# Second layer of a graph network: one tile of every second chunk fetched row by row by SP and ScalarE

## What was changed

In turns 0, 2, ... 122 GpSimd leaves out the last tile. Its 128 rows come into a space of their own (`rows_far`) by 128 transfers of one row each, and VectorE copies them into `rows_x` before the last group of `pair`. For turn 0 one gather ahead of the loop does it; for the others SP begins 80 of the transfers (40 and 40) and ScalarE 48 (16, 8, 8, 16), spread over the two turns ahead. Each loads the node numbers of its rows into a row of `source_ids`, takes them into registers eight at a time, and issues a transfer at the loaded address.

```diff
--- before.py
+++ after.py
@@ -340,6 +340,10 @@
         at_type = sb("at_type", [R, 2, SE], BF16)
         key_rows = sb("key_rows", [P, 2, SE], BF16)
         u_window = sb("u_window", [P, 2, 3 * M1], BF16)
+        rows_far = sq_space[:, 0:F]
+        source_ids = sq_space[0:1, F:F + P].bitcast(I32)
+        BY_SP, BY_ACT = (40, 40), (16, 8, 8, 16)
+        FROM_ACT, LONE = sum(BY_SP), TS - 1
         idx = sb("idx", [P, 2, TS], U32)
         rows_x = sb("rows_x", [P, 2, TS, M1])
         pair = sb("pair", [P, TS, M1])
@@ -381,6 +385,8 @@
         s_got = [sem(f"gathered_{g}") for g in range(NG)]
         s_put = [sem(f"scattered_{c}") for c in range(GT)]
         s_lastput = [sem(f"last_scattered{c}") for c in range(GT)]
+        s_sp_rows, s_act_rows, s_ids = s_put[0:2], s_put[2], s_put[3:5]
+        s_lone, s_lone0 = s_lastput[0:2]
         s_dve = sem("dve_edge_steps")
         s_chk0 = sem("check_edges_set")
         s_chk = sem("check_loaded")
@@ -489,6 +495,8 @@
         s_res = sem("result_ready")
         s_fin = sem("result_stored")
 
+        src_all = src.rearrange("(s c) -> s c", c=SE)
+
         block = ctx.enter_context(nc.Block())
         NW_DMAS = 6
 
@@ -501,6 +509,23 @@
         def count_from_one(eng, *sems):
             for s in sems:
                 eng.sem_inc(s, ONE)
+
+        def fetched(i):
+
+            return i.b == 0 and (i.whole is not None or i.n == 2 * PAIRS)
+
+        def ids_of(i, a, e):
+
+            return src_all[i.ds(), LONE * P + a:LONE * P + e]
+
+        def single_rows(eng, kind, a, n, done):
+
+            for r in range(a, a + n, 8):
+                loaded = nc.values_load_multi_w_load_instructions(
+                    source_ids[0:1, r:r + 8], engines=[kind], min_val=0, max_val=N - 1,
+                    skip_runtime_bounds_check_because="edge sources are node numbers, as for the gathers of whole tiles")[1]
+                for j, node in enumerate(loaded):
+                    eng.dma_start(rows_far[r + j:r + j + 1, :], h1_dram[bass.ds(node, 1), :]).then_inc(done, 16)
 
         def of_batch(k, q):
 
@@ -705,10 +730,21 @@
                     sp.wait_ge(s_ud, 16)
                     turn_loads(Turn(0))
                     turn_loads(Turn(1))
+                    count_from_one(sp, *s_sp_rows)
+                    sp.wait_ge(s_h1d, 16)
+                    sp.sem_inc(s_sgate, 1)
                     with sp.Fori(0, PAIRS) as k:
-                        for b in range(2):
-                            turn_loads(Turn(k, b + 2))
-                            turn_store(Turn(k, b))
+                        sp.dma_start(source_ids[:, 0:FROM_ACT], ids_of(Turn(k, 2), 0, FROM_ACT)).then_inc(s_ids[0], 16)
+                        turn_loads(Turn(k, 2))
+                        sp.wait_ge(s_ids[0], Turn(k, 0).pairs(16))
+                        sp.sem_inc(s_sgate, 1)
+                        sp.wait_ge(s_lone, Turn(k, 0).pairs(1))
+                        sp.sem_inc(s_sgate, 1)
+                        single_rows(sp, mybir.EngineType.SP, 0, BY_SP[0], s_sp_rows[0])
+                        turn_store(Turn(k, 0))
+                        turn_loads(Turn(k, 3))
+                        single_rows(sp, mybir.EngineType.SP, BY_SP[0], BY_SP[1], s_sp_rows[1])
+                        turn_store(Turn(k, 1))
                     for i in range(2 * PAIRS, S):
                         if i + 2 < S:
                             turn_loads(Turn(i + 2))
@@ -831,6 +867,8 @@
                 pool.sem_inc(s_gate, 1)
                 for p, (a, e) in enumerate(GROUPS):
                     for t in range(a, e):
+                        if t == LONE and fetched(i):
+                            continue
                         nc.gpsimd.indirect_dma_start(
                             rows_x[:, i.b, t, 0:F], None, h1_dram,
                             bass.IndirectOffsetOnAxis(ap=idx[:, i.b, t:t + 1], axis=0)).then_inc(s_gotx[i.b][p], 16)
@@ -859,7 +897,12 @@
                 nc.gpsimd.memset(wblock[:], 0.0).then_inc(s_wz, 1)
                 nc.gpsimd.memset(step_sel[:], 0.0).then_inc(s_wz, 1)
                 nc.gpsimd.memset(win_sb[:], 0.0).then_inc(s_wz, 1)
+                pool.wait_ge(s_idxr, 1)
+                pool.sem_inc(s_gate, 1)
                 pool.wait_ge(s_h1d, 16)
+                pool.sem_inc(s_gate, 1)
+                nc.gpsimd.indirect_dma_start(rows_far, None, h1_dram,
+                                             bass.IndirectOffsetOnAxis(ap=idx[:, 0, LONE:TS], axis=0)).then_inc(s_lone0, 16)
                 with pool.Fori(0, PAIRS) as k:
                     for b in range(2):
                         gather_turn(Turn(k, b))
@@ -1056,11 +1099,22 @@
                 list_turn(Turn(i), *(Turn(i + n) if i + n < S else None for n in (1, 2)))
             dst_copy(Turn(S))
 
-            def turn(i):
+            def lone_rows(n):
+
+                single_rows(act, mybir.EngineType.Activation, FROM_ACT + sum(BY_ACT[0:n]), BY_ACT[n], s_act_rows)
+
+            def turn(i, ahead=False):
 
                 act.wait_ge(s_scored, i + 1)
                 act.sem_inc(s_agate, 1)
                 nc.scalar.activation(att[:, 1, :], att[:, 0, :], ACT.Tanh, scale=float(F) ** -0.5).then_inc(s_atted, 1)
+                if ahead and i.b == 0:
+                    act.wait_ge(s_ids[1], i.pairs(16))
+                    act.sem_inc(s_agate, 1)
+                    act.wait_ge(s_lone, i.pairs(1))
+                    act.sem_inc(s_agate, 1)
+                if ahead:
+                    lone_rows(3 * i.b)
 
                 act.wait_ge(s_st2, i + ONE)
                 for q, (c, n) in enumerate(((0, 4), (4, KD - 4))):
@@ -1069,6 +1123,8 @@
                     ins = nc.scalar.copy(z_sb[:, :, c:c + n, :].rearrange("p b c d -> p c b d"),
                                          z_ps[q][:, 0:n * ZC].rearrange("p (c b d) -> p c b d", c=n, b=KB))
                 ins.then_inc(s_zsb, 1)
+                if ahead and i.b == 0:
+                    lone_rows(1)
 
                 act.wait_ge(s_place, i + ONE)
                 act.wait_ge(s_st2, i + (1 + ONE))
@@ -1079,6 +1135,8 @@
                 act.wait_ge(s_place, i + (1 + ONE))
                 act.sem_inc(s_agate, 1)
                 nc.scalar.copy(win_sb[:, i.b, :], win_ps).then_inc(s_wcopied, 1)
+                if ahead and i.b == 0:
+                    lone_rows(2)
 
             act.wait_ge(s_flag, 1)
             unfit = act.value_load(flag[0:1, 0:1], min_val=0, max_val=4 * P)
@@ -1132,9 +1190,13 @@
                         act.wait_ge(s_um, g - 1)
                     act.sem_inc(s_agate, 1)
                     nc.scalar.copy(h_turned[0:n, g % 2, :], turned2[g % 2][0:n, 0:P]).then_inc(s_htc, 1)
+                count_from_one(act, s_act_rows)
+                act.wait_ge(s_h1d, 16)
+                act.sem_inc(s_agate, 1)
                 with act.Fori(0, PAIRS) as k:
+                    act.dma_start(source_ids[:, FROM_ACT:P], ids_of(Turn(k, 2), FROM_ACT, P)).then_inc(s_ids[1], 16)
                     for b in range(2):
-                        turn(Turn(k, b))
+                        turn(Turn(k, b), ahead=True)
                 for i in range(2 * PAIRS, S):
                     turn(Turn(i))
             with act.Else():
@@ -1802,7 +1864,16 @@
 
                 dve.wait_ge(s_uv, i + 3)
                 for p, (a, e) in enumerate(GROUPS):
-                    dve.wait_ge(s_gotx[i.b][p], i.pairs(16 * (e - a)))
+                    lone = fetched(i) and e == TS
+                    if i.b == 0 and e == TS and not fetched(i):
+                        dve.wait_ge(s_gotx[0][p], i.pairs(16 * (e - a - 1)) + 16)
+                    else:
+                        dve.wait_ge(s_gotx[i.b][p], i.pairs(16 * (e - a - lone)))
+                    if lone:
+                        for n, done in zip((*BY_SP, sum(BY_ACT)), (*s_sp_rows, s_act_rows)):
+                            dve.wait_ge(done, i.pairs(16 * n) + (ONE - 16 * n))
+                        nc.vector.tensor_copy(rows_x[:, 0, LONE, 0:F], rows_far).then_inc(s_lone, 1)
+                        dve.wait_ge(s_lone, i.pairs(1))
                     step(nc.vector.tensor_tensor(pair[:, a:e, :], rows_x[:, i.b, a:e, :], of_group(p, a, e, 0, M1), ALU.mult))
                 dve.wait_ge(s_chain, chain.value())
                 nc.vector.tensor_reduce(att[:, 0, :], pair[:], AX_X, ALU.add).then_inc(s_scored, 1)
@@ -1950,6 +2021,7 @@
                 parts.done(nc.vector.tensor_tensor(u_parts[:, :, 2 * M1:3 * M1], u_wide[:], u_parts[:, :, M1:2 * M1], ALU.subtract))
                 dve.sem_inc(s_u3, 1)
                 dve.wait_ge(s_wz, 4)
+                dve.wait_ge(s_lone0, 16)
                 one_hots(Turn(0))
                 with dve.Fori(0, PAIRS) as k:
                     for b in range(2):
```

## The program it belongs to

```python
h = jnp.maximum(_layernorm(x, axis=-1), 0.0)
x = x + _L0_gnn_ref(h, edge_weight, edge_index)      # first layer: a weighted Laplacian
h = jnp.maximum(_layernorm(x, axis=-1), 0.0)
# second layer
x = h[src]                                           # a row of 32 floats for each edge
y = h[dst]
msg = jnp.einsum('eb,ebo->eo', w_comp[etype], jnp.einsum('ei,bio->ebo', x, weight))
a = jnp.tanh(jax.nn.relu(jnp.sum((x @ A1_w.T + A1_b) * (y @ A2_w.T + A2_b + rel_emb[etype]), axis=-1) / scale))
nei = jax.ops.segment_sum(a[:, None] * msg, dst, num_segments=N)
curr = h[src[last_e]] @ self_loop_weight             # last_e: the last edge into a node
h_new = jnp.where((in_deg > 0)[:, None], nei + curr, jnp.zeros_like(nei))
```

## Where the time went without the edit

| what | before |
|---|---|
| time, median of 3 (lowest, highest) | 6364.41 us (6361.51, 6367.4) |
| time of the profiled execution, its span | 6368.02 us, 6366.0 us |
| granted TensorE clock, mean | 0.766 |
| busy over the span: PE, VectorE, ScalarE, GpSimd | 67%, 68%, 24%, 47% |
| the gathers of the second layer (L834), all on GpSimd | 3125, 2982.3 us busy, 1000.4 us idle ahead of them |
| their share of the chain that ended last | 43% |

### One profiled run, no edit

How to read it: one execution, slowest core, us unless ns; L and a number is a source line. 1 busy time by engine, 2 the same in 40 slices (tenths; PEclk the granted TensorE clock), 3 DMA queues, 4 the chain that set the end, 5 groups by cost and what they waited for, 6 DMA issues and landing times.

```text
span 6366.0 us, 157320 instructions
## 1 busy us (share of the span) xinstructions
PE 4262.4 (67%) x60498; PEld 3146.1 (49%) x60498; DVE 4358.6 (68%) x6046; ACT 1532.1 (24%) x6647; POOL 2987.7 (47%) x3143
## 2 busy tenths in 40 slices
PE   4777767888888866666666666666666666666665
PEld 3666656666666644444444444444444444444443
DVE  7999999999999985555555555555555555555554
ACT  3333326666666640000000000000000000000000
POOL 0000000000000007777777777777777777777775
PEclk8889889999999986666666666666666666666666
DMA  4000002233332321000000000000000000000001
GB/s 99 5 5 5 5 26 102 108 108 108 109 108 108 108 90 29 14 14 14 14 14 14 15 14 14 14 14 14 14 14 14 14 14 14 14 14 14 15 14 32
DMA packets 217937, 236.96 MB, mean 37 GB/s; under 512 B 138170, under 2 KB 188219, under 8 KB 216369
## 3 DMA queue, kind: packets, MB, share of 16 engines
q1 hardware_dynamic: 117891, 184.96, 9.0%
q0 software_dynamic: 100000, 51.40, 5.5%
HBM read 218.16 MB, written 17.95 MB: 37 GB/s over the span
## 4 chain that ended last, share of the span: by engine, by line
POOL 43%; issue 29%; DVE 24%; PE 2%; DMA 1%; DVEq 1%; SPq 0%; POOLq 0%; ACT 0%; ACTq 0%
POOL rows_x L834 43%; DVE node_hot L1760 8%; DVE hot_space L1623 5%; DVE value L1751 2%; DVE value L1744 2%; DVE at_slot L1737 2%; DVE sq_space L1744 1%; DVE sq_space L1629 1%; DVE sq_space L1751 1%; DVE rank_now L1640 0%; DMA selectors<-in_edge_type_dram 0%; PE bank L1375 0%; DVE ranks_of L1635 0%; DVE coef_at L1828 0%; PE bank L1311 0%
## 5 line engine op out<-in xcount | busy, mean ns | idle before, releaser
L834 POOL DMA_INDIRECT rows_x<-h,idx x3125 | 2982.3, 954 | 1000.4 <-issue 990.1
L1311 PE MATMUL bank<-key_rows,ident 125*128 125x512 bf16 x1750 | 918.1, 551 | 690.8 <-DVE at_dst L1784 580.3
L1806 DVE TENSOR_TENSOR pair<-rows_x,bank 128x330 f32<-128x330 f32 x375 | 165.2, 442 | 1764.4 <-PE bank L1325 932.3
L858 POOL MEMSET rows_x<- 128x50 f32 x1 | 0.2, 188 | 2337.6 <-DMA lap_rows<-lap_out 2337.6
L1760 DVE TENSOR_TENSOR node_hot<-node_no,node_now 128x2436 bf16<-128x2436 bf16 (+1 forms) x648 | 1017.4, 1573 | 0.0
L1311 PEld LDWEIGHTS bank<-key_rows,ident 125*128 (+1 forms) x1750 | 220.0, 131 | 1379.8 <-DVE at_dst L1784 929.2
L1338 PE MATMUL bank<-coef_at,rows_x 128*32 128x119 f32 x6250 | 368.5, 404 | 711.9 <-DVE coef_at L1828 711.9
L1338 PEld LDWEIGHTS bank<-coef_at,rows_x 128*32 128x32 f32 x6250 | 317.3, 171 | 734.4 <-issue 731.6
L1069 ACT COPY z_sb<-bank 128x476 f32<-128x476 f32 x250 | 134.7, 539 | 2035.4 <-PE bank L1338 2035.0
L1284 PE MATMUL bank<-node_hot,value 128*99 128x348 bf16 x2988 | 521.7, 315 | 152.9 <-DVE node_hot L1760 152.9
L1784 DVE TENSOR_SCALAR at_type<-bank,part 86x512 bf16<-86x512 f32 x875 | 559.3, 684 | 83.1 <-PE bank L1311 61.1
(11 more groups left out here) (199 smaller groups left out, 5655.6 us busy)
## 6 DMA issues: line engine op xcount, KB each, us to landing
at_slot<-slot_rows SPq DMA_DIRECT2D x180, 672.0 KB, 3.9
rows_x<-h,idx POOLq DMA_INDIRECT x3125, 2.4
at_slot<-slot_rows SPq DMA_DIRECT2D x36, 640.0 KB, 3.8
h<-hn SPq DMA_DIRECT2D x2, 1568.0 KB, 7.0
u_window<-u_parts SPq DMA_DIRECT2D x125, 24.8 KB, 1.7
windows<-h_parts SPq DMA_DIRECT2D x125, 24.0 KB, 1.7
u_parts<-u_parts_sb SPq DMA_DIRECT2D x1, 2425.5 KB, 7.7
h_parts<-windows SPq DMA_DIRECT2D x1, 2352.0 KB, 7.4
```

Source lines behind the costliest of these rows:

```text
L834: nc.gpsimd.indirect_dma_start(rows_x[:, i.b, t, 0:F], None, h1_dram, bass.IndirectOffsetOnAxis(ap=idx[:, i.b, t:t + 1], axis=0)).then_inc ...
L1311: nc.tensor.matmul(spread_ps[n % 2][0:rows, 0:e - a], ident16[0:S, i.ds()].broadcast_to([S, rows]), key_rows[0:S, q, a:e], start=True, sto ...
```

## Forecast, written ahead of the run

The prediction took GpSimd's gathers, 43% of the span, to bound the second layer. From 6364 us it took 77 us and allowed 1 to 3 us for the start: 6290 us, range 6280 to 6345 us.

## On the chip

The kernel now needs 1.3% less time.

The changed kernel took 6280.89 us (median of 4; 6278.15 to 6282.15), the kernel before 6362.96 us on the same chip: a ratio of 0.987 (95% interval 0.9853 to 0.9887), 82 us less.

A forecast was written before the change was run, and what follows sets the result against it.

The forecast's parts named there:

- GpSimd bounds the layer: Second layer: GpSimd never waits for another engine, idling only 0.30 us of issue before each gather; 43% of the span.
- 77 us less, 61 x 1.256 us: GpSimd's gathers: one fewer in 62 chunks, one added ahead of the loop, at 1.256 us each, 77 us less.
- The rows come for nothing: Single-row transfers on SP and ScalarE: hidden within some 62 us per pair of chunks, at 0.45 to 0.6 us a row.
- the limit: SP's second forty rows: about 27 us before VectorE wants them, so up to 0.68 us a row is hidden.
- The way to the other side: SP comes too late and sets the pace: SP's second forty rows at about 0.8 us each land some 5 us late per pair: 6560 us; chance of slower 0.17.
- VectorE's loop has 7 us to spare in each chunk: Second layer: VectorE waits 1.29 and 5.77 us for gathered rows, so about 7 us per chunk can absorb its added work.
- The 1 to 3 us for the start: Start of the changed kernel: a cost of 1 to 3 us, set against the 77 us saved.

## Looking back

### Why the prediction was right in direction, and where it was off

**The cause.** The kernel became 82 us faster mainly because GpSimd, which sets the pace of the second layer, has 61 gathers fewer to begin, at 0.94 us busy and 0.30 us of issue each, 76 us in all. Shown by giving them back: with every transfer and copy of the change kept but all 25 tiles gathered, the kernel took 6359.74 us against 6372.83 us of the kernel before on that chip, a ratio of 0.998 against 0.987 with the change. That is 71 us of the 82 (53 to 88 by the ends of the intervals); between the traces of these two kernels, GpSimd's busy and idle time differ by 81 us for 62 gathers. Most of the rest, by the traces, is a shorter hold of gathers, described below.

**GpSimd bounds the layer.** Right: but for 10 to 13 us of waiting for TensorE, its only idle time within the loop is issue before and after, and it is 43% of the chain in both.

**77 us less, 61 x 1.256 us.** Right for what it names, but the sum missed a term. Forecast were 74 us in all, 82 came. Before, in 120 of 125 turns a gather began shortly after VectorE's comparison `place`, which reads two operands from SBUF, and was held by it: 0.1 to 0.4 us longer than 0.94 us, 25 us in sum, by the timeline of all turns. The change delays VectorE in every second turn: from the end of a chunk's last gather to `place` it is 12.87 us there, 12.44 us before. Some 0.22 us of that are the new copy, the rest stands in front of the copy, where VectorE works out how many single rows it must wait for. In those turns the gather has begun by the time `place` starts and is not held; 61 turns with a held gather remain, 11 us in sum. These 14 us are the most of the 15.4 us of GpSimd's busy time that the missing gathers do not explain. That they came as a gain is luck: with the transfers left out and those waits on constants, `place` came 12.68 us after the last gather, and 113 turns had a held gather, 35 us in sum. That `place` holds them is shown: with one of its inputs read from PSUM, the accumulators' memory, the kernel before took 6351.09 us instead of 6373.01 us on one chip, and GpSimd was busy 2970.5 us, against 2987.7 us in the trace of before.

**The rows come for nothing.** Right. SP's price was put at 0.45 to 0.6 us a row, and it was 0.496 us; the limit was put at 0.68 us, and the second forty rows were issued 8 us before VectorE's copy. In 62 turns the copy waited for single rows once, for 2.3 us. GpSimd's gathers that were not held took 0.944 us before and beside the transfers. With the transfers left out the kernel was no faster, 6303.56 us (ratio 0.989), though its gathers were held longer; with the hold shortened by PSUM as well it took 6280.97 us (ratio 0.985). ScalarE's rows lay in its idle time as said: 7.15 us for sixteen, ahead of a copy that still waited 15.36 us for TensorE.

**The way to the other side: SP comes too late and sets the pace.** It did not happen at forty rows twice a pair, and it is real: with all 128 rows on SP a pair of turns took 76.15 us instead of 61.3 us, and the kernel 7184.11 us.

**VectorE's loop has 7 us to spare in each chunk.** Wrong in size, without harm to the time here. The wait for rows was read as slack, but TensorE's spreading of keys ran in the same microseconds. With only 15 tiles gathered, the wait for rows went and 3.69 us of waiting for TensorE came in its place: 5921.35 us, about 3.6 us a turn gained, not 7.

**The 1 to 3 us for the start.** Not borne out as a term of its own. The first gather of the loop starts 2.8 us later, but 1.4 us of that are the gather ahead of the loop, which the count of 61 already holds. The other 1.4 us, from 2382.49 to 2383.88, is the time at which the layer's first gather could begin. In the kernel without transfers and with `place` reading from PSUM, which has the same gather ahead of the loop, that was 2381.33, earlier than before, so no run shows that the change causes it.

### What to carry to other kernels

Where one engine's only idle time is issue, count its instructions and give some of them to engines that wait: the price per piece on the receiving engine (0.496 us a row here) against the time until the piece is wanted says how many it can take. A wait of an engine beside the bound is not its slack: another engine may be working under it, and here only taking the bound away (gathering fewer tiles) showed what remains. And when a run that leaves work out comes back slower, compare the busy time at an equal instruction count first: 2944.7 against 2914.7 us in the same 3082 instructions of GpSimd (without the single-row transfers, and with them) said where to look, in the length of the gathers.

### What the runs showed of the hardware

A gather of GpSimd that begins while VectorE's `place` runs, with both inputs in SBUF, is held to a fixed moment: in 120 turns of the kernel before it ended 1.49 to 1.50 us after `place` began, whatever its own start (1.27 us long when it began 0.22 us after, 1.15 at 0.34, 1.02 at 0.47). Where it began just ahead, as in 62 turns of the changed kernel, it took 0.94 to 0.96 us. VectorE is hardly slowed: `place` takes 0.67 us where it holds a gather, and 0.67 to 0.71 us where the gather began ahead. In the run with all 128 rows on SP the next such operation of VectorE, the 0.33 us comparison into `rank_hot`, did the same to gathers that met it: those that began 0.70 to 0.84 us after `place` all ended 1.81 to 1.82 us after it.

The Trainium skill, "SBUF — State Buffer", section "Who interferes with whom", says that a VectorE instruction with two SBUF inputs contends with a GpSimd instruction that reads SBUF, and that one with at most one such input, outside the two-port modes, does not. The first half agrees with these traces; of the second only a part does. In the kernel before, none of the gathers that began within VectorE's `coef_at` (251) or `pair` (302), each with one input in PSUM, took more than 0.96 us; but with one input of `place` in PSUM a gather at 0.22 us still took 1.00 to 1.11 us. The same page of the Trainium skill, section "SBUF: two separate sides", has fp32 copies from SBUF to SBUF lock GpSimd out while it writes descriptors. VectorE's new copy is one, 128 x 32 in 0.18 us, and none of the 62 gathers that it overlapped took more than 0.95 us; a longer one was not run.

The phase between two engines that are locked to one another repeats from turn to turn, so that a small hold is paid in nearly all turns of a kind or in nearly none: before in 60 of the even and 60 of the odd turns, in the changed kernel in 1 even and 60 odd ones. Shifts of `place` by 0.24 and 0.43 us in the even turns took the sum of the holds from 25 us to 35 and 11 us.
